# Part of the first recurrent pass placed inside the graph convolution, the normalised adjacency made earlier, and a new order in the attention

## The edit

- Twelve of the 16 units of p = 1 (batches 0 to 11) run in steps 9 to 20 of the graph convolution, one in each: TensorE does the nine matmuls last in the step, ScalarE the three gate tanhs last in its step and the fourth tanh in the step after, VectorE the rest in the step after. Their input weights are transposed early (`early`). The four units that are left run as before.
- The four products of the graph convolution now have one PSUM bank each; the three gates take banks 4, 6 and 7. T1 has one buffer for two.
- From step 9 on ScalarE normalises a batch one step sooner in the pipeline, but later in its own order: after the high part of the first weight product, ahead of that of the second.
- The normalised adjacency is made in place from the transposed adjacency, in 20 VectorE parts (five for each of four rows) and four ScalarE copies inside passes p = 3 and p = 4; the mask is made there too. The transposes, the scaling, the splits and the mask at the start of the graph attention are gone.
- In the attention ScalarE makes the column of the next batch first in its step. VectorE takes the first two score rows before the layer-norm statistics and adds the output before it writes the softmax bias.

```diff
...
             for p in range(1, SKIP + 1):
                 R_ = lstm_units(p)[2]
                 after = (p + 1, 0) if 1 < p < SKIP else None
-                for r in range(R_ - 1):
+                for r in range(UNITS_BESIDE // 2 if p == 1 else 0, R_ - 1):
                     body(p, r, (p, r + 1) if p > 1 else None)
                 body(p, R_ - 1, after)
+        def hat_slot(p, r, s, k):
+
+            at = SUB[p] + (r * p + s) * 2 + k - SUB[SKIP]
+            at = at + 12 if 0 <= at < 8 else (at + 24) // 2 if -24 <= at < 0 and at % 2 == 0 else 5 * CH
+            return divmod(at, 5) if at < 5 * CH else None
+
         def begun(p, r):
             return p > 2 or (p == 2 and not (isinstance(r, int) and r == 0))
...
         GROUPS = [("adj", 0), ("adj", 1), ("adj", 2), ("adj", 3), ("rowsum", 0), ("vec", 0), ("bg1", 0),
                   ("colsum", 0), ("diag", 0), ("deg", 0), ("tw", 0), ("dinv", 0), ("bnw", 0), ("fold", 0),
-                  ("wih", 0), ("wih", 1), ("wih", 2), ("wih", 3), ("whh", 0), ("whh", 1), ("whh", 2),
-                  ("ahat", 0), ("ahat", 1), ("ahat", 2), ("ahat", 3)]
-        BANKS = [3, 4, 5, 6, 5, 6, 7] + [7] * 7 + [0, 1, 2, 3] + [1, 5, 7] + [4, 5, 6, 7]
-        BEFORE_GCN, INPUT_WEIGHTS, STATE_WEIGHTS, A_HAT = range(0, 4), range(14, 18), range(18, 21), range(21, 25)
-        WITH_GCN = {2: range(4, 7), 3: range(7, 8), 4: range(8, 9), 5: range(9, 10), 6: range(10, 11), 7: range(11, 12),
-                    8: range(12, 13), 9: range(13, 14), NB + 3: INPUT_WEIGHTS}
+                  ("early", 0), ("wih", 0), ("wih", 1), ("wih", 2), ("wih", 3), ("whh", 0), ("whh", 1), ("whh", 2)]
+        BANKS = [3, 4, 5, 6, 5, 6, 7] + [7] * 7 + [5] + [0, 1, 5, 0] + [1, 5, 1]
+        BEFORE_GCN, INPUT_WEIGHTS, STATE_WEIGHTS = range(0, 4), range(15, 19), range(19, 22)
+        WITH_GCN = {2: range(4, 7), 3: range(7, 8), 4: range(8, 9), 5: range(9, 10), 6: range(10, 11), 7: range(11, 13),
+                    8: range(13, 15), NB + 3: INPUT_WEIGHTS}
+        EARLY, BESIDE = 14, 9
+        UNITS_BESIDE = NB - MIX
         L2_EARLY = {NB: range(0, 2), NB + 1: range(2, 3), NB + 2: range(3, 5), NB + 3: range(5, 7)}
...
                 if st.has(2):
                     b, r = st.b(2), st.ring(2, 2)
                     pe.wait_ge(gcn_h, b + 1)
-                    if st.from_(2, 2):
-                        pe.wait_ge(gcn_agg_split, b - 1)
+                    if st.from_(2, 1):
+                        pe.wait_ge(gcn_agg_split, b)
                     for c in range(CH):
                         if isinstance(b, int) and b == 0:
                             pe.wait_ge(prep_done, c + 1)
-                        mm = product(pe, bank[r][:, :], (Hh[:, r, c, :], Hl[:, r, c, :]), (Ath[:, c, :], Atl[:, c, :]),
+                        mm = product(pe, bank[0][:, :], (Hh[:, r, c, :], Hl[:, r, c, :]), (Ath[:, c, :], Atl[:, c, :]),
                                      c == 0, c == CH - 1)
                     mm.then_inc(gcn_agg, 1)
                 if st.has(3):
...
                     if st.from_(5, 1):
                         pe.wait_ge(gcn_o_split, b)
                     for c in range(CH):
-                        mm = product(pe, bank[6][:, :], (Yh[:, r, c, :], Yl[:, r, c, :]), (Ath[:, c, :], Atl[:, c, :]),
+                        mm = product(pe, bank[3][:, :], (Yh[:, r, c, :], Yl[:, r, c, :]), (Ath[:, c, :], Atl[:, c, :]),
                                      c == 0, c == CH - 1)
                     mm.then_inc(gcn_o, 1)
+                if 0 <= st.j - BESIDE < UNITS_BESIDE:
+                    q = st.j - BESIDE
+                    if q % MIX == 0:
+                        pe.wait_ge(gcn_o_split, q + MIX)
+                    if q == 0:
+                        pe.wait_ge(prep_done, EARLY + 1)
+                    else:
+                        pe.wait_ge(all_gates, q)
+                    xs = (col_view(Chm, 1, q // 2, q % 2, 0), col_view(Clm, 1, q // 2, q % 2, 0))
+                    for g in (0, 2, 3):
+                        gs = slice(g * P, (g + 1) * P)
+                        product(pe, bank[4 + g][:, :], (WEh[:, gs], WEl[:, gs]), xs).then_inc(gate_mm, 1)
             pipeline(pe, 10, 2, 5, gcn_step, lambda j: prepare(WITH_GCN.get(j, ())))
...
                 for g in groups:
                     kind, c = GROUPS[g]
                     bk = bank[BANKS[g]][:, :]
-                    if kind in ("adj", "bnw", "wih", "whh"):
+                    if kind in ("adj", "bnw", "early", "wih", "whh"):
                         act.wait_ge(prep_mm, g + 1)
                     if kind == "adj":
                         i = act.activation(Ath[:, c, :], bk, ACT.Copy)
                     elif kind == "bnw":
                         i = act.activation(bn_wh[:, :, :].rearrange("p a b -> p (a b)"), bk[:, 0:HALVES * P], ACT.Copy)
+                    elif kind == "early":
+                        i = act.activation(WEh, bk, ACT.Copy)
                     elif kind == "wih":
                         i = act.activation(WXh[:, c, :], bk, ACT.Copy, scale=1.0 if c == 0 else 0.5)
                     elif kind == "whh":
                         i = act.activation(WHh[:, c, :], bk, ACT.Copy, scale=0.5)
-                    elif kind == "ahat":
-                        act.wait_ge(ahat_tmp, c + 1)
-                        i = act.activation(Ath[:, c, :], Th[:, c, :], ACT.Copy)
                     else:
                         continue
                     i.then_inc(prep_hi, 1)
             def gcn_step(st):
-                if st.has(1):
-                    b = st.b(1)
-                    if st.from_(1, 2):
-                        act.wait_ge(gcn_h, b - 1)
-                    ln_apply(act, st, 1, 0, 2)
+                def normed(lag):
+                    if st.from_(lag, 2):
+                        act.wait_ge(gcn_h, st.b(lag) - 1)
+                    ln_apply(act, st, lag, 0, 2)
+
+                if st.has(1) and st.j <= BESIDE:
+                    normed(1)
                 if st.has(2):
                     b, r = st.b(2), st.ring(2, 2)
                     act.wait_ge(gcn_agg, b + 1)
                     if st.from_(2, 2):
                         act.wait_ge(gcn_z, b - 1)
-                    act.activation(Gh[:, r, :], bank[r][:, :], ACT.Copy).then_inc(gcn_agg_hi, 1)
+                    act.activation(Gh[:, r, :], bank[0][:, :], ACT.Copy).then_inc(gcn_agg_hi, 1)
+                if 0 <= st.j - 1 - BESIDE < UNITS_BESIDE:
+                    first_tanh(st.j - 1 - BESIDE)
                 if st.has(3):
                     b, r = st.b(3), st.ring(3, 2)
                     act.wait_ge(gcn_z_sum, b + 1)
                     if st.from_(3, 2):
                         act.wait_ge(gcn_y, b - 1)
-                    act.activation(Zh[:, r, :], T1[:, r, :], ACT.Relu).then_inc(gcn_z_hi, 1)
+                    act.activation(Zh[:, r, :], T1, ACT.Relu).then_inc(gcn_z_hi, 1)
+                if st.has(0) and st.j >= BESIDE:
+                    normed(0)
                 if st.has(4):
                     b, r = st.b(4), st.ring(4, 2)
                     act.wait_ge(gcn_y_sum, b + 1)
...
                 if st.has(5):
                     b = st.b(5)
                     act.wait_ge(gcn_o, b + 1)
-                    act.activation(mixed(Chm, st, 5), bank[6][:, :], ACT.Relu).then_inc(gcn_o_hi, 1)
+                    act.activation(mixed(Chm, st, 5), bank[3][:, :], ACT.Relu).then_inc(gcn_o_hi, 1)
+                if 0 <= st.j - BESIDE < UNITS_BESIDE:
+                    q = st.j - BESIDE
+                    if q > 0:
+                        act.wait_ge(h_split, q)
+                    for n, g in enumerate((0, 2, 3)):
+                        act.wait_ge(gate_mm, 3 * q + n + 1)
+                        i = act.activation(first_gates[g], bank[4 + g][:, :], ACT.Tanh,
+                                           bias=lstm_bias[:, 0, g:g + 1], scale=1.0 if g == 2 else 0.5)
+                        if n == 1:
+                            i.then_inc(cell_gates, 1)
+                    i.then_inc(all_gates, 1)
+            def first_tanh(q):
+                act.wait_ge(cell_new, q + 1)
+                act.activation(first_gates[0], first_gates[2], ACT.Tanh, scale=0.5).then_inc(cell_tanh, 1)
             def gcn_between(j):
                 prepare(BEFORE_GCN if j == 1 else WITH_GCN.get(j, ()))
                 if j == 1:
...
                 act.activation(tile_view(TC[:, k, :], p), tile_view(CC[:, k, :], p), ACT.Tanh,
                                scale=0.5).then_inc(cell_tanh, 1)
+            def hat_high(slot):
+                if slot and slot[1] == 3:
+                    c = slot[0]
+                    act.wait_ge(hat_scaled, c + 1)
+                    act.activation(Ath[:, c, :], hat[c % 2], ACT.Copy).then_inc(hat_hi, 1)
+
             def lstm_pair(p, r, following):
                 for s in range(p):
                     for k in range(2):
...
             def att_step(st):
```

(118 more changed lines are left out.)

35 lines of the change are left out of this document (15 added, 20 removed).

## The program it belongs to

```python
def _L0_gnn_ref(x, adj, Wg0, bg0, Wg1, bg1, Wih, Whh, bih, bhh):
    h = jax.nn.relu(jnp.einsum('ts,bsh->bth', adj, x @ Wg0 + bg0))
    h = jax.nn.relu(jnp.einsum('ts,bsh->bth', adj, h @ Wg1 + bg1))
    for p in range(1, MAX_SKIP + 1):          # MAX_SKIP = 4
        nw = Tv // p
        wins = h[:, :nw * p, :].reshape(Bv * nw, p, Hd)
        last = _lstm_last(Wih[p - 1], Whh[p - 1], bih[p - 1], bhh[p - 1], wins)
        idx = jnp.arange(nw) * p + (p - 1)
        h = h.at[:, idx, :].set(last.reshape(Bv, nw, Hd))
    return h
...
def _L2_gnn_ref(features, A, ...):
    A_norm = A + jnp.eye(n, dtype=A.dtype)
    deg = jnp.sum(A_norm, axis=0) + jnp.sum(A_norm, axis=1) - jnp.diagonal(A_norm)
    dinv = jax.lax.rsqrt(deg)
    A_hat = A_norm * dinv[:, None] * dinv[None, :]
    agg = jnp.einsum('nm,bmd->bnd', A_hat, features)
...
# x is (16, 512, 128) fp32, adj is (512, 512); four layers, each on relu(layernorm(x))
x = x + L0(h, adj)   # two graph convolutions, then LSTM passes p = 1 to 4
x = x + L1(h, adj)   # graph attention: e = s1 + s2, masked where adj == 0, softmax, times h @ W
x = x + L2(h, adj)   # A_hat aggregate, linear, batch norm, relu, linear, batch norm
x = x + L3(h, adj)   # causal attention with adj added to the scores
```

## The kernel as it stood

| what | value |
|---|---|
| time, median of 3 runs | 842.2 us (841.0 to 842.97) |
| profiled execution: time / span | 842.76 us / 841.0 us |
| busy: TensorE, VectorE, ScalarE, GpSimd | 760.5, 643.2, 580.5, 241.6 us |
| graph convolution, slice 80 to 100 us: TensorE, VectorE, ScalarE busy | 20.00, 16.22, 11.17 us |
| pass p = 3, slice 280 to 300 us: TensorE, VectorE, ScalarE busy | 19.71, 15.78, 14.23 us |
| start of the graph attention, slice 420 to 440 us: TensorE busy, granted clock | 12.43 us, 0.60 |
| attention, slice 740 to 760 us: TensorE, VectorE, ScalarE busy | 18.13, 16.33, 15.15 us |

### One profiled run, no edit

The page is one execution under the profiler, slowest core; times in us unless marked ns, Lnnn a source line. Parts: engine busy times, 40 slices in busy tenths (PEclk is TensorE's granted clock), DMA queues, the critical chain, the costliest instruction groups (busy, mean ns, idle before and its releaser), DMA issues.

```text
span 841.0 us, 12214 instructions
## 1 busy us (share of the span) xinstructions
PE 760.5 (90%) x3726; PEld 586.4 (70%) x3726; DVE 643.2 (76%) x1664; ACT 580.5 (69%) x1209; POOL 241.6 (29%) x737
## 2 busy tenths in 40 slices
PE   5999998989999999999569999989996948999986
PEld 4788887767889999878446666656773326777774
DVE  4888776797887877777879999876884746878773
ACT  4555554897777677566389999975774827777772
POOL 5654430000000000010456555255760024232310
PEclk9999999999999999999769999999997978999999
DMA  7600000000000000000000000001000000101111
GB/s 218 158 1 1 1 1 1 0 1 1 0 1 1 1 1 1 1 0 1 0 1 1 2 1 1 1 2 51 0 2 0 1 0 1 39 26 35 30 33 43
DMA packets 21466, 13.90 MB, mean 17 GB/s; under 512 B 749, under 2 KB 19866, under 8 KB 21402
## 3 DMA queue, kind: packets, MB, share of 16 engines
q1 hardware_dynamic: 21402, 13.13, 5.5%
HBM read 8.94 MB, written 4.19 MB: 16 GB/s over the span
## 4 chain that ended last, share of the span: by engine, by line
PE 67%; DVE 13%; ACT 11%; issue 6%; POOL 1%; DMA 1%; SPq 0%; DVEq 0%; ACTq 0%; POOLq 0%
PE bank L297 11%; PE bank L299 11%; PE bank L298 11%; PE bank L692 11%; ACT scratch_f L897 5%; PE bank L518 4%; PE bank L774 4%; PE bank L660 3%; PE bank L664 3%; PE bank L710 3%; PE bank L661 3%; DVE scratch_f L1262 2%; PE bank L698 2%; PE bank L734 2%; DVE scratch_f L1311 1%
## 5 line engine op out<-in xcount | busy, mean ns | idle before, releaser
L897 ACT ACTIVATE scratch_f<-bank,lstm_bias 128x512 f32<-128x512 f32 (+1 forms) x252 | 145.1, 638 | 22.5 <-PE bank L664 15.5
L488 POOL TENSOR_TENSOR scratch_f<-col_hi,col_lo 128x512 f32<-128x512 f32 x16 | 34.9, 2184 | 322.6 <-DVE col_lo L1278 252.0
L290 ACT ACTIVATE scratch_f<-x_stream,ln_bias,ln_rstd 128x128 f32<-128x128 f32 x256 | 104.7, 483 | 27.0 <-POOL ln_bias L282 26.9
L692 PE MATMUL bank<-scratch_f 128*128 128x512 f32 (+3 forms) x256 | 95.8, 517 | 4.2 <-DVE scratch_f L1311 4.2
L297 PE MATMUL bank<-col_hi,scratch_r 128*128 128x512 f32 (+1 forms) x252 | 93.4, 370 | 4.3 <-ACT scratch_f L897 3.2
L298 PE MATMUL bank<-col_lo,scratch_r 128*128 128x512 f32 (+1 forms) x252 | 92.9, 369 | 0.0
L299 PE MATMUL bank<-col_hi,scratch_r 128*128 128x512 f32 (+1 forms) x252 | 92.8, 368 | 0.0
L297 PE MATMUL bank<-adjT_hi,scratch_r 128*128 128x512 f32 x192 | 79.1, 412 | 3.3 <-DVE col_lo L1219 2.1
L948 ACT ACTIVATE scratch_f<-scratch_f,soft_bias 128x512 f32<-128x512 f32 (+3 forms) x128 | 80.6, 633 | 0.0
L518 PE MATMUL bank<-ident,scratch_f 128*128 128x128 f32 x304 | 52.2, 301 | 29.9 <-ACT scratch_f L1057 15.9
L692 PEld LDWEIGHTS bank<-scratch_f 128*128 128x128 f32 x256 | 46.3, 190 | 43.8 <-issue 37.0
(11 more groups left out here) (192 smaller groups left out, 1907.7 us busy)
## 6 DMA issues: line engine op xcount, KB each, us to landing
x_stream<-in_x SPq DMA_DIRECT2D x16, 256.0 KB, 5.0
out_x<-x_stream SPq DMA_DIRECT2D x16, 256.0 KB, 2.3
adj_rows<-in_adj SPq DMA_DIRECT2D x2, 1024.0 KB, 6.3
scratch_f<-in_L_gnn_Whh SPq DMA_DIRECT2D x1, 768.0 KB, 11.0
scratch_f<-in_L_gnn_W SPq DMA_DIRECT2D x2, 128.0 KB, 2.4
scratch_f<-in_L_gnn_Wqkv SPq DMA_DIRECT2D x1, 192.0 KB, 2.8
scratch_f<-in_L_gnn_Wg SPq DMA_DIRECT2D x2, 64.0 KB, 6.0
gat_w<-in_L_gnn_W SPq DMA_DIRECT2D x1, 64.0 KB, 1.7
```

What stands on the lines that cost most here:

```text
L290: i = act.activation(N[:, st.ring(lag, ring), c, :], X[:, bass.ds(b, 1), c, :].rearrange("p o d -> p (o d)"), ACT.Relu, bias=nbias[:, r, c ...
L692: mm = pe.matmul(bank[7][:, t0:T], N[:, r, c, :], PT[:, c, t0:T], start=(c == 0), stop=(c == CH - 1))
L897: i = act.activation(tile_view(TG[:, k, g, :], p), tile_view(bank[4 * k + g], p), ACT.Tanh, bias=lstm_bias[:, p - 1, g:g + 1], scale=1.0 i ...
```

## Timing with the edit

New time over old: 1.0060, so slower.

The changed kernel takes 847.54 us (median of 8 runs, 845.88 to 848.69) against 842.2 us before: a ratio of 1.0060 with a 95% interval of 1.0047 to 1.0073. It is slower by about 5 us, where 832 us was forecast.

The account below looks back on a forecast made before the run. It took TensorE to bound the graph convolution, with a ScalarE and VectorE loop setting the steps with moved units; 842.2 - 3.5 - 2.5 - 4 = 832 us, range 823 to 840 us.

Parts of the forecast that it names:

- the twelve units are worth 29.5 us in pass p = 1: Pass p = 1: twelve units moved out save 12 x 2.46 = 29.5 us, ScalarE leading there.
- a loop of VectorE and ScalarE: Graph convolution step: gate tanhs, cell, its tanh, state, split, sum, high part, normalisation, last products' high parts; 9.5 to 10.2 us.
- 2.4 us longer a step, 19 us in all: Graph convolution, full steps 9 to 16: each grows by 2.4 us, 19 us together, from the ScalarE and VectorE loop.
- 6.5 us for the last steps: Graph convolution's last steps: 6.5 us added; fewer matmuls, but bound by the same ScalarE and VectorE loop.
- Plus 0.5 us for the early weights: Graph convolution: 0.5 us added for the weights made early for the moved units.
- the net gain of 3.5 us: Graph convolution and pass p = 1: 29.5 us saved less the added step and early-weight costs, 3.5 us net.
- 2.5 us off at the start of the graph attention: Start of graph attention: splits on the chain for 2.19 us, mask and diagonal sums gone; 2.5 us saved.
- nothing for the work moved into the passes: Splits' VectorE work moves into passes where TensorE is busy nearly throughout, mostly into waits for a tanh; no charge.
- 0.3 us off each step of the attention, 4 us: Attention: column, 0.81 us, made first; next scores soon wait for the queries' split; 0.3 us of 13 steps, 4 us.
- The strongest way to the slower side: Graph convolution: loop makes steps over 11.5 us, twelve cost some 44 us, total near 850 us; slower's chance 0.08.

## Review

### Why the prediction was wrong

The main cause of the outcome: the change saves 28.8 us in pass p = 1 by moving twelve units, but its rearrangement of the weights and of ScalarE's order costs more than the move gains. With three things of that arrangement undone at once (a PSUM bank shared by two groups of weights in one step, a third group of state weights ahead of the last units, the normalisation in the middle of ScalarE's step), the units still moved, the kernel took 835.59 us, 1.03% under the kernel before; as changed it took 847.54 us, 0.60% above. With the units in their old place and the rest of the change kept it took 840.47 us, so the move itself pays.

- *TensorE bounds the graph convolution, and the twelve units are worth 29.5 us in pass p = 1.* Right: 28.8 us by the traces.
- *In the full steps a loop of VectorE and ScalarE takes over, 2.4 us longer a step, 19 us in all.* Nearly right in sum: six steps of 10.3 to 10.7 us for 7.6 to 8.5 us, two of 8.0 us, 17.6 us together. It is so only in part for the reason given. With the normalisation moved behind the tanhs alone the step fell from 10.63 to 9.73 us, in which TensorE never waits, and the kernel took 842.4 us; TensorE's own work thus makes 16.6 us of these eight steps by the traces, and the loop some 1 us, beside 2.2 us in the step ahead of them. TensorE, running ahead, waited for the loop in four steps only: 0.40, 0.71, 0.69 and 0.41 us. Nor was the loop the one that was named. It doesn't pass through the gate tanhs; VectorE does ten operations in its written order, from the split of a finished batch to the next sum, and ScalarE its four behind them. The Trainium skill ("PSUM — Partial Sum Buffer", section "Engine vs sequencer instructions") says that the queues of ScalarE, VectorE and GpSimd are strictly first in, first out. The trace agrees: ScalarE stood 3.48 us in front of one high part, and the high part of a finished batch stood behind it in the queue and began at 121.53 us, some 5 us after TensorE had ended that batch (116.28 us).
- *6.5 us for the last steps, bound by that same loop.* Near in size, but by luck: the last three cost 5.1 us, and with 6.65 to 7.46 us a step they lie below any estimate of the loop, 9.5 us at least. ScalarE had no batch left to normalise, and TensorE worked through them with waits of 0.23 and 1.81 us.
- *"Plus 0.5 us for the early weights": this is the step that failed.* It priced the transposes as work of TensorE and not as waits. Steps 8 and 9 of the graph convolution, where the groups of weights now stand closer together, cost 7.7 us. The seam to pass p = 1, from the last batch to the first gate tanh of the units left, to which the prediction gave no term of its own, cost 6.4 us, of which some 2 us are the twelfth unit's matmuls (with the wait there taken away the seam was 5.3 us, for 3.3 us before the change). That is 14 us for 0.5 us, which turns the net gain of 3.5 us into a loss of 8.4 us. In step 7 TensorE waited 2.49 us for VectorE to empty a bank that two groups now shared; with a bank of its own for the second group alone batch 3 came 8.43 us after batch 2, not 12.71 us, and the kernel took 844.27 us. Some 1.6 us of this difference are half clock behind the wait, which four other executions with that wait did not have. Ahead of the last units it waited 4.51 us for a split that VectorE made only after the whole twelfth unit; with that group of weights put off until after pass p = 1, and waited for only where its bank is used, the kernel took 840.66 us. Of the rest of steps 8 and 9, 2.2 us are the step into the new order of ScalarE, in which it normalises two batches: 11.1 us long, it took 9.0 us with the normalisation last.
- *2.5 us off at the start of the graph attention, nothing for the work moved into the passes.* 2.2 us off; but 1.7 us were paid in passes p = 2 to 4, with or without the moved units.
- *0.3 us off each step of the attention, 4 us.* The step fell from 8.46 to 8.10 us, and the next scores then waited 0.21 us for the split of the queries, as foreseen; that is 3.95 us, less 0.8 us lost while the pipeline filled. With the units in their old place these two parts made the kernel 0.36% faster (840.47 us).
- *The strongest way to the slower side, a loop of over 11.5 us a step:* it ended on that side, but not that way; the step stayed at 10.63 us.

### What to carry to other kernels

When work moves into another stage, price what has to be ready for it sooner: each group of weights there takes a bank, and if the bank is shared, the bounding engine waits for the place of the evacuation in another engine's queue. Ask of each new wait of the bounding engine where its release stands in the order of the engine that gives it; if it is not needed yet, put the wait where its bank or its data is first used, and follow it to the next stage, since it may only move. Where two engines that run in order hand work to each other twice a step, their operations in series can set the step though neither is full, as in the steps of 10.63 us here: whatever nobody waits for in that step belongs at the end of the queue. And where the bounding engine runs ahead of such a loop, count what the loop costs at its end, not step by step: here steps up to 0.9 us above TensorE's own 9.73 us, with the step that led into them, cost 3.2 us by the traces, since two steps of 8.03 us behind them made up the rest.

### What the runs showed of the hardware that was not expected

- The chain of waits named GpSimd in each full step, 5.4 us from its first operation to its last (113.96 to 119.36 us); with VectorE's statistics taken one batch sooner, so that GpSimd was out of the way, the step fell by 0.3 us only (10.63 to 10.32 us). A chain names the releaser that came last, and another of nearly the same length can stand right behind it.
- GpSimd's operations were slower beside some of VectorE's: the first of the eleven took 0.91 us in the changed step, while VectorE ran an operation with two inputs from SBUF (113.78 us) and a copy (114.37 us); beside an operation of VectorE with one of its inputs in PSUM (117.30 us), such an operation took 0.20 us (117.51 us). The whole scale took 5.4 us there and 4.3 us in the step before the change (97.71 to 101.96 us). The Trainium skill ("SBUF — State Buffer", sections "SBUF: two separate sides" and "Who interferes with whom") says that the two engines share a pair of ports as an exclusive lock held for a whole instruction. The trace agrees.
- TensorE's wait of 2.49 us for the shared bank was followed by the clock at 1.2 GHz (0.50 from 58 to 61 us) in the profiled execution of the changed kernel, and by full clock (1.00) after waits of 2.46 to 2.48 us in four other kernels with the same code there. The step to batch 3 took 12.71 us in the one and 11.12 to 11.14 us in the others, for 8.43 us without the wait, so the same wait cost 2.7 or 4.3 us.
